# Moving a weight-rounding step within the attention loop of a fused cross-attention and feed-forward kernel

**Profile.** One profiled execution on the slowest core, in us unless ns is written; L12 is line 12 of the kernel. 1 busy time (PEld: TensorE's weight loads), 2 busy tenths in 40 slices (PEclk: granted clock), 3 DMA queues, 4 the chain that ended last, 5 costly groups with the idle time before them and its releaser, 6 DMA issues.

```text
span 459.4 us, 14672 instructions
## 1 busy us (share of the span) xinstructions
PE 399.0 (87%) x4462; PEld 311.7 (68%) x4462; DVE 423.5 (92%) x1245; ACT 421.8 (92%) x1460; POOL 386.8 (84%) x360
## 2 busy tenths in 40 slices
PE   0447976899999999999999999999999679788885
PEld 0336755588788878878788787888887546555553
DVE  3889999799999999999999999999999868999995
ACT  3688999899999999999999999999999589899972
POOL 2127676699999999999999999999999967888882
PEclk9998999899999999999999999999999999999999
DMA  8941853347445444444544544554666531000011
GB/s 291 429 193 25 294 96 71 70 94 160 100 105 115 110 98 112 112 107 101 113 109 97 114 113 93 115 114 92 116 107 103 116 70 24 11 25 34 23 36 58
DMA packets 140238, 50.18 MB, mean 109 GB/s; under 512 B 135856, under 2 KB 137904, under 8 KB 139312
## 3 DMA queue, kind: packets, MB, share of 16 engines
q1 hardware_dynamic: 139920, 48.78, 42.8%
q10 hardware_dynamic: 288, 1.05, 0.6%
HBM read 14.16 MB, written 2.10 MB: 35 GB/s over the span
## 4 chain that ended last, share of the span: by engine, by line
PE 53%; DVE 17%; POOL 13%; issue 11%; ACT 3%; DMA 2%; POOLq 0%; DVEq 0%; SPq 0%; ACTq 0%
PE KQ L386 17%; PE EB L386 14%; PE SO L386 14%; PE TK L386 4%; POOL rkq L553 3%; POOL phl L565 2%; POOL stage L607 2%; DVE ham L1242 2%; POOL work L543 2%; DMA stage<-in_wqP 2%; PE TM L1388 2%; POOL qshl L530 2%; POOL hrr L613 1%; DVE work L897 1%; DVE wqs L956 1%
## 5 line engine op out<-in xcount | busy, mean ns | idle before, releaser
L553 POOL TENSOR_TENSOR rkq<-kqe,negh 128x8 f32<-128x8 f32 x65 | 107.0, 1646 | 13.4 <-DVE kqe L1085 13.2
L721 ACT ACTIVATE work<-SO,nbias,rkq 128x128 f32<-128x128 f32 x256 | 111.7, 527 | 0.8 <-DVE kqe L1085 0.6
L386 PE MATMUL KQ<-hT,wqs 128*128 (+1 forms) x1536 | 101.9, 224 | 11.6 <-DVE qhl L1076 8.4
L386 PEld LDWEIGHTS KQ<-hT,wqs 128*128 128x128 f16 x1536 | 93.9, 100 | 18.4 <-issue 13.8
L386 PE MATMUL EB<-As,wvo 128*128 128x256 f16 x768 | 95.4, 274 | 0.2 <-issue 0.2
L530 POOL TENSOR_TENSOR qshl<-work,qshl 128x512 f16<-128x512 f32 x64 | 74.5, 1165 | 19.9 <-ACT work L745 19.9
L386 PEld LDWEIGHTS EB<-As,wvo 128*128 128x128 f16 x768 | 75.6, 99 | 23.0 <-issue 0.8
L565 POOL TENSOR_TENSOR phl<-work,phl 128x512 f16<-128x512 f32 x64 | 74.1, 1158 | 5.6 <-DVE phl L1155 5.4
L543 POOL TENSOR_TENSOR work<-work,rinv 128x512 f32<-128x512 f32 x64 | 66.6, 1040 | 4.1 <-DVE rinv L1042 4.1
L721 ACT ACTIVATION_READ_ACCUMULATOR work<-SO,nbias,rkq 128x1 f32 x256 | 62.1, 245 | 0.0
L386 PEld LDWEIGHTS SO<-kT,qhl 128*128 128x128 f16 x768 | 47.2, 97 | 18.3 <-issue 12.0
(11 more groups left out here) (158 smaller groups left out, 908.9 us busy)
## 6 DMA issues: line engine op xcount, KB each, us to landing
xs<-in_xP SPq DMA_DIRECT2D x4, 512.0 KB, 21.2
stage<-in_wqP SPq DMA_DIRECT2D x4, 512.0 KB, 10.8
wvo<-in_woP SPq DMA_DIRECT2D x1, 2048.0 KB, 18.1
out<-wqs SPq DMA_DIRECT2D x16, 128.0 KB, 1.7
raw<-in_ctxT ACTq DMA_DIRECT2D x1, 1024.0 KB, 6.5
wvo<-in_wvP SPq DMA_DIRECT2D x1, 1024.0 KB, 13.7
raw<-in_ctxP SPq DMA_DIRECT2D x1, 1024.0 KB, 20.0
kT<-khl SPq DMA_TRANSPOSE x64, 2.7
```

The costliest lines, as they stand in the source:

```text
L386: last = matmul(out, lhsT=left(i), rhs=right(j), start=start and n == 0, stop=stop and n == 2)
L553: pool.tensor_tensor(rkq[:, g % 4, :], kqe[:, g % 2, :], negh[:, 0:2 * HG], ALU.pow).then_inc(root_ok, 1)
L721: ins = act.activation(pe[:, s, c], SB[:, c], ACT.Exp, scale=rkq[:, (g - AT_X + 1) % 4, HG + h:HG + h + 1], bias=nbias[:, s, h:h + 1], acc ...
```

**Starting point.**

| what | value |
|---|---|
| time, median of 3 runs | 460.64 us (459.96 to 461.1) |
| the profiled execution's own time | 461.22 us |
| its span in the profile | 459.4 us |
| granted TensorE clock, mean | 0.991 |
| TensorE matmul / weight load, busy | 399.0 us (87%) / 311.7 us (68%) |
| VectorE busy | 423.5 us (92%) |
| ScalarE busy | 421.8 us (92%) |
| GpSimd busy | 386.8 us (84%) |
| chain that ended last | PE 53%, DVE 17%, POOL 13%, issue 11%, ACT 3%, DMA 2% |

**Computes.**

```
x = x + attention(layernorm(x), ctx)      # 16 batches, 128 queries x 128 keys, 16 heads of 128
    q = rmsnorm(h @ Wq) * gq;  k = rmsnorm(ctx @ Wk) * gk;  v = ctx @ Wv
    out = softmax(q k^T / sqrt(128)) v @ Wo
x = x + ffn(layernorm(x))                 # hidden width 1024
    s  = 1 / max(mean(|w|), 1e-5)         # for w_gate, w_up and w_down
    qw = clip(round(w * s), -1, 1) / s    # ternary weights
    h  = silu(qx @ qw_gate) * (qx @ qw_up);  out = quant(rmsnorm(h)) @ qw_down
```

**Modification.** ScalarE's rounding of the chunk, still in the step with `g` = 0, moves from ahead of the exponentials to the place between the squares of k and the high half of o. VectorE's clamp moves from `g` = 0 to `g` = 1, its minimum from `g` = 1 to `g` = 2; their place within a step stays.

```diff
             def step(b, g):          # ScalarE
-                ffn_round(b, g)
                 exponentials(b, g)
                 q_pieces(b, g)
                 k_squares(b, g)
+                ffn_round(b, g)
                 o_high(b, g)
...
             def ffn_ternary(b, g):   # VectorE
-                if not isinstance(b, int) and g == 1:
+                if not isinstance(b, int) and g == 2:
...
             def ffn_clamp(b, g):     # VectorE
-                if not isinstance(b, int) and g == 0:
+                if not isinstance(b, int) and g == 1:
```

**Estimate beforehand.** The prediction took VectorE, filled from step to step and feeding TensorE's query product, to decide a pass: about 0.35 us later, less some 0.1 us slack, 0.25 us times 12 on 460.6 us. It predicted 463.4 us, range 458.6 to 466.0 us.

**After the run.** The edit cost 1.2% of the run time.

The changed kernel takes 466.26 us (465.65 to 466.5, 4 runs) beside 460.3 us for the kernel before: ratio 1.0119, 95% interval 1.0094 to 1.0144. The sign is as forecast; the time lies just above the top of the range, 466.0 us.

A forecast was written before the change was run, and what follows sets the result against it.

The forecast's parts named there:

- The sign: Whole kernel: slower, from 460.6 us to 463.4 us; slower by over 0.3% was given a chance of 0.57.
- the exponentials of the step with the rounding gain only some 0.1 us: ScalarE, loop: without the rounding ahead, exponentials start only some 0.1 us sooner, since VectorE's bias ends at 201.93 us.
- the 0.61 us of rounding: ScalarE, loop: the rounding comes again before the next step's exponentials, so VectorE's awaited sums come no earlier than before.
- the clamp costs about 0.33 us in the next step: VectorE, one step on: the clamp, 0.41 us, falls where VectorE has no gap, about 0.33 us net of overlap.
- the minimum costs 0.20 us in the step of the residual: VectorE, one step further on, with the residual: the minimum takes 0.28 us, 0.20 us net.
- `q_low` and TensorE's query product decide a pass: Loop: the query product needs VectorE's low half of the query, so VectorE, filled across steps, decides a pass.
- the wait ahead of the query product was TensorE's only loss: TensorE, loop: almost gapless on the chain; its only loss is this wait, 2.6 us in 11 passes, about 0.24 a pass.
- The sum, 0.25 us a pass and 3 us in all: Loop: plus 0.25 us a pass, times 12 passes, gives plus 3 us on 460.6 us, 463.6 us.
- a slack at TensorE: TensorE: some 0.1 us of slack may absorb part of the query low half's delay of about 0.35 us.
- The way to the other side: Earlier exponentials pull VectorE forward, the 0.24 us query-product wait vanishes in 12 passes, ending near 457.7 us; faster: 0.20.

**Why the prediction was right in its sign and too small in its size.**

The measured cause: a pass of the loop grew from 19.55 to 20.03 us, 0.47 us in each of 12 passes, by two parts. ScalarE's rounding left a place where it was nearly hidden behind a wait for VectorE's bias and now delays the next step's exponentials: moved alone it took the pass to 19.82 us, 0.27 us more. VectorE's minimum now stands in the stretch that VectorE runs without a gap, from the k norm of `g` = 2 to the bias of `g` = 3: on top of the moved rounding, VectorE's two moves added another 0.20 us.

- That the exponentials of the step with the rounding gain only some 0.1 us, because VectorE's bias holds them, was right: they followed the bias by 0.35 us before and by 0.26 us after, and ScalarE then waited for the bias 0.45 us a pass.
- That the 0.61 us of rounding, put ahead of the next step's exponentials, leaves the sums no earlier, and so costs nothing further, is the step that failed. The exponentials of `g` = 1 came 5.18 us behind those of `g` = 0 instead of 4.94 us, and those of `g` = 2 came 4.80 us behind instead of 4.68 us; less the 0.09 us won at the bias this is the 0.27 us a pass that the rounding cost when moved alone. It is charged less than its 0.61 us because ScalarE had stood in a wait for VectorE's bias there: from o's high half to the exponentials of `g` = 1 it took 0.87 us before (206.19 to 207.06 us) and 0.48 us after (207.89 to 208.37 us). The prediction charged only VectorE for the move. With VectorE as changed and the rounding left out, or in its old place, a pass took 19.67 us both times; in its new place 20.03 us.
- That the clamp costs about 0.33 us in the next step was wrong too, in the other direction. With the rounding in its new place, clamp and minimum both in `g` = 0 gave 19.83 us, clamp in `g` = 0 and minimum in `g` = 1 gave 19.82 us: in those steps VectorE waits for ScalarE's squares anyway. In the full change, with the clamp in `g` = 1, the k norm of `g` = 2 still starts 0.03 us behind the end of ScalarE's last square, as before it, and the 0.20 us above 19.82 us are all accounted for by the stretch that holds the minimum (5.40 us instead of 5.20 us), which leaves nothing for the clamp. A clamp moved alone was not run.
- That the minimum costs 0.20 us in the step of the residual was right, measured 0.20 us from the k norm of `g` = 2 to the bias of `g` = 3.
- That `q_low` and TensorE's query product decide a pass holds when VectorE's operations alone are moved: query product to row maximum 12.91 us, to `q_low` 5.87 us, to the next query product 0.88 us, together 19.66 us of a pass of 19.67 us. In the changed kernel it is another ring that sets 20.03 us: VectorE's bias (`g` = 3), ScalarE's exponentials of `g` = 0, 1 and 2, VectorE's k norm of `g` = 2 and its next bias. TensorE's wait ahead of the query product, 5.8 us in 11 passes instead of 2.6 us, follows from it. Before the change both paths held VectorE in the step with `g` = 2: the row maximum started 0.94 us behind TensorE's first score product (213.85 to 214.79 us), about as with VectorE's operations moved alone (0.93 us), and the k norm 0.03 us behind the end of ScalarE's last square. After the change these are 1.09 us and 0.03 us: TensorE's path has slack there, ScalarE's has none.
- That the wait ahead of the query product was TensorE's only loss was an incomplete reading. Between 100 and 340 us of the kernel before, the weight loads for the products into `SO` waited as well, 5.0 us in 22 times. Both are waits of weight loads: the matrix products themselves are recorded busy for 215.1 us of the 215.1 us in the 11 passes. After the change they stand idle for 3.0 us of 220.3 us.
- The sum, 0.25 us a pass and 3 us in all, thus charged VectorE 0.35 us where it cost 0.20 us, took off 0.1 us for a slack at TensorE that did not show in the full change, and charged 0 for the rounding where it cost 0.27 us. The charge for the clamp, which no run shows, stood by luck in for part of the missing one.
- The way to the other side, VectorE pulled forward through the pass, did not come: the bias, which starts the pass's exponentials, is itself the last link of VectorE's gapless stretch.

The share of busy time could not tell which engine to look at. The Trainium skill's "Perfetto Trace Analysis", in "Identifying the Most-Contended Engine", takes, of VectorE, ScalarE and GpSimd, the engine with the highest occupancy as the most contended. In the loop of the changed kernel ScalarE was busy 215.2 us, GpSimd 213.7 us and VectorE 212.4 us of 220.3 us, too close to tell, and GpSimd with its low half cut from 1,158 to 671 ns left the pass at 20.07 us: here occupancy did not find the bound, the distances and waits between the starts of dependent instructions did.

**What to carry to other kernels.**

Where several engines are each nearly full, write a pass as a closed ring of starts (who released whom) and price a move by each distance on the ring: an operation that stands in a wait for another engine is close to free, and the same operation one wait later is charged, if not in full. Charge the moving engine's own step as well as the engines that read its result. An engine whose busy time and waits add up to the pass may still be a follower; shorten its work once and see whether the pass moves before it is called the bound.

**What the runs showed of the hardware that was not expected.**

The time at which the loop is entered moved by some microseconds between kernels whose code ahead of it is the same. A possible cause is seen in the run with the rounding moved alone. Ahead of the loop TensorE stood idle for 1.96 us, and the granted clock then was 0.50, its lower level of 1.2 GHz, from 44 to 46 us, under fp32 products. That stretch of the run (us, TensorE busy, granted clock, DMA share, GB/s):

```profile
44.00:46.00 2.00, 2.00 (x6) 0.50 0.00 0
```

And its TensorE timeline:

```profile
43.22 1.77 PE L1310 MATMUL SO<-wvo 128*128 128x256 f32 x4 [1.96 <-DVE hT L908]
44.77 1.91 PE L1310 MATMUL EB<-wvo 128*128 128x256 f32 x4
```

In the changed kernel the four products of the second row took 1.03 us (43.71 to 44.74 us), with 0.94 granted from 42 to 44 us and 1.00 from 44 to 46 us. The eight profiled executions divide the same way: the five with 0.50 granted from 44 to 46 us entered the loop at 102.98 to 103.41 us, the three with 1.00 at 99.39 to 101.39 us. That the clock there delays the entry is not shown: nothing was run to change it alone.
